# A third buffer for the exponentials of attended rows in a two-layer graph-attention and expert kernel

## What was changed

Columns 512 to 1023 of `a_rows`, which hold the second layer's attention vector until its weights are centred before the first group, become a third buffer for exponentials. Pairs are numbered through (4g + q) and take the buffers in turn, modulo 3. ScalarE waits for VectorE's L1416 of the pair three before. The two banks of attended rows, and all orders of work on all engines, stay.

```diff
         a_rows = carve(2 * 2 * D)
         junk = carve(D)
+        elu_e.append(a_rows[:, 2 * D:2 * D + 512])
...
             def exp_of_rows(L, g, q):
                 act.wait_ge(H_mm[L], at(4 * g + q + 1))
-                act.wait_ge(x_done[L], at(4 * g + q - 1))
-                A(elu_e[q % 2], bank[6 + q % 2][:], ACT.Exp, bias=plus_one[:]).then_inc(elu_exp[L], 1)
+                act.wait_ge(x_done[L], at(4 * g + q - 2))
+                A(elu_e[(4 * g + q) % 3], bank[6 + q % 2][:], ACT.Exp, bias=plus_one[:]).then_inc(elu_exp[L], 1)
...
-                stt(xs(t, 2), elu_e[q % 2], 1.0, xs(t, 2), ALU.min, ALU.add).then_inc(x_done[L], 1)
+                stt(xs(t, 2), elu_e[(4 * g + q) % 3], 1.0, xs(t, 2), ALU.min, ALU.add).then_inc(x_done[L], 1)
```

## The program it belongs to

```python
# x: (128, 64, 256) float32
x = x + _L0_gnn_ref(_layernorm(x), adj, L0_gnn_W, L0_gnn_a)
x = x + _L0_ffn_ref(_layernorm(x), ...)      # 8 experts, top 2, gelu, width 256
x = x + _L1_gnn_ref(_layernorm(x), adj, L1_gnn_W, L1_gnn_a)
x = x + _L1_ffn_ref(_layernorm(x), ...)      # 8 experts, top 2, relu, width 512

def _gnn_ref(h, adj, W, a):
    Wh = h @ W
    e = (Wh @ a1)[:, :, None] + (Wh @ a2)[:, None, :]     # layer 1: leaky, 0.2
    attention = softmax(where(adj > 0, e, -9e15), axis=-1)
    return elu(attention @ Wh)                             # elu(h) = max(h, 0) + min(exp(h), 1) - 1
```

## Baseline

| what | value |
|---|---|
| time, median of 3 runs | 1316.89 us |
| profiled execution: time, span | 1316.73 us, 1314.8 us |
| TensorE matmul busy | 1057.7 us (80%) |
| VectorE busy | 940.3 us (72%) |
| ScalarE busy | 549.4 us (42%) |
| GpSimd busy | 710.7 us (54%) |
| granted TensorE clock, mean | 0.888 |
| attention of layer 1, one group | about 24 us (VectorE busy 20.97 of 24.00 us between 618 and 642 us) |

### Profiler output for the unedited kernel

One profiled execution on the slowest core, in us unless ns is written; L12 is line 12 of the kernel. 1 busy time (PEld: TensorE's weight loads), 2 busy tenths in 40 slices (PEclk: granted clock), 3 DMA queues, 4 the chain that ended last, 5 costly groups with the idle time before them and its releaser, 6 DMA issues.

```text
span 1314.8 us, 31684 instructions
## 1 busy us (share of the span) xinstructions
PE 1057.7 (80%) x9408; PEld 887.6 (68%) x9409; DVE 940.3 (72%) x1888; ACT 549.4 (42%) x1231; POOL 710.7 (54%) x754
## 2 busy tenths in 40 slices
PE   6999765369999993568677487579999998899995
PEld 4777554258888882356465373368989987788984
DVE  4788888966777773568888788946677665566663
ACT  3666564912222221577887584112222322122221
POOL 4567667047666644778771281045543207677773
PEclk9999865569999997789998757689999999899998
DMA  9311233025555553336453554457776625444440
GB/s 285 77 49 41 81 113 128 1 65 170 167 166 161 170 149 125 92 101 182 143 153 81 143 194 123 24 146 220 207 216 191 162 82 147 122 134 130 143 142 25
DMA packets 126095, 172.53 MB, mean 131 GB/s; under 512 B 35109, under 2 KB 94000, under 8 KB 125744
## 3 DMA queue, kind: packets, MB, share of 16 engines
q0 software_dynamic: 28288, 83.03, 23.5%
q1 hardware_dynamic: 89504, 88.22, 21.2%
q10 hardware_dynamic: 8208, 0.07, 0.9%
HBM read 100.87 MB, written 71.44 MB: 131 GB/s over the span
## 4 chain that ended last, share of the span: by engine, by line
PE 47%; issue 19%; DVE 13%; POOL 12%; DMA 4%; ACT 3%; SPq 1%; POOLq 0%; DVEq 0%; ACTq 0%
PE bank L984 19%; PE bank L998 18%; PE bank L967 4%; POOL WREG L605 4%; PE bank L791 3%; DVE X L1329 2%; POOL X L688 2%; POOL WREG L653 2%; ACT b_bc L1057 2%; DVE arena L1675 1%; DVE stats L1319 1%; POOL out L705 1%; DVE X L1409 1%; DVE X L1416 1%; DVE arena L1676 1%
## 5 line engine op out<-in xcount | busy, mean ns | idle before, releaser
L1228 ACT ACTIVATE arena<-bank,b1T 128x256 f32<-128x256 f32 (+1 forms) x464 | 176.4, 458 | 508.6 <-PE bank L984 508.6
L998 PE MATMUL bank<-WREG,arena 128*128 x2544 | 300.8, 273 | 17.1 <-issue 12.2
L984 PE MATMUL bank<-arena,WREG 128*128 128x256 f16 (+1 forms) x2784 | 311.4, 266 | 2.7 <-DVE arena L1739 2.6
L998 PEld LDWEIGHTS bank<-WREG,arena 128*128 128x128 f16 x2544 | 245.9, 98 | 53.2 <-issue 23.9
L984 PEld LDWEIGHTS bank<-arena,WREG 128*128 x2784 | 252.3, 99 | 32.2 <-issue 3.8
L1745 DVE CAST arena<-arena 128x1024 f16<-128x1024 f32 (+1 forms) x140 | 81.7, 584 | 192.0 <-ACT arena L1228 191.9
L677 POOL DMA_INDIRECT arena<-split_tokens,gather_row x136 | 134.7, 991 | 123.6 <-DVE gather_row L1716 47.1
L791 PE MATMUL bank<-wg_sb,arena 128*128 128x258 f32 x512 | 139.6, 420 | 49.2 <-ACT arena L1030 41.4
L605 POOL DMA_INDIRECT WREG<-expert_outputs,pos_both x128 | 127.6, 997 | 63.8 <-issue 36.8
L688 POOL DMA_INDIRECT X<-token_rows,gather_row x72 | 73.5, 1021 | 158.2 <-DMA first_rows<-X 66.7
L791 PEld LDWEIGHTS bank<-wg_sb,arena 128*128 128x128 f32 x512 | 101.3, 207 | 73.0 <-ACT arena L1030 43.3
(11 more groups left out here) (213 smaller groups left out, 1496.9 us busy)
## 6 DMA issues: line engine op xcount, KB each, us to landing
first_rows<-X SPq DMA_DIRECT2D x72, 257.0 KB, 3.5
expert_outputs<-arena SPq DMA_DIRECT2D x68, 256.0 KB, 2.8
X<-in_x SPq DMA_DIRECT2D x16, 512.0 KB, 6.0
split_tokens<-WREG SPq DMA_DIRECT2D x16, 512.0 KB, 2.9
stage_w<-in_L_ffn_W SPq DMA_DIRECT2D x16, 512.0 KB, 4.5
token_rows<-X SPq DMA_DIRECT2D x8, 1024.0 KB, 6.8
token_rows<-WREG SPq DMA_DIRECT2D x16, 512.0 KB, 3.6
stage_w<-in_L_ffn_w SPq DMA_DIRECT2D x16, 256.0 KB, 2.7
```

The lines of the kernel that those rows point to most:

```text
L984: last = mm(hb, w1_at(L, ea, wh, kc, fc), tT[:, tb:tb + width], start=n == 0, stop=n == 3 * KC - 1)
L998: last = mm(ob[a], hsrc[:, h0:h0 + P], w2_at(L, e[a % len(e)], wh, fc), start=fc == 0 and n == 0, stop=fc == FC - 1 and n == 2)
L1228: ins = A(hid[:, h0:h0 + width], bank[2 + 2 * (u % 2) + fc // 2][:, b0:b0 + width], ACT.Gelu if L == 0 else ACT.Relu, bias=cut(b1T, ea * F ...
```

## Expected

The chain VectorE, ScalarE, next softmax was taken to bound second-layer groups: six give about 9 us at most; gathers cut four to 2 or 3 us, two keep about 1.3 and 2: 5.5 us, 1311.4 us, range 1307.0 to 1315.5.

## Measured

The kernel now needs 0.54% less time.

The kernel with three buffers took 1309.72 us (median of 5 runs, 1307.7 to 1311.5) against 1316.89 us for the kernel before, measured beside it (1313.26 to 1317.8): 7.2 us less, a ratio of 0.9946 with a 95% interval of 0.9933 to 0.9959. In the kernel after, every line behind the new one has a number higher by one: L1085 of before is L1086, L1409 is L1410, L1416 is L1417, L1389 is L1390, L1329 is L1330.

A forecast was written before the change was run, and what follows sets the result against it.

The forecast's parts named there:

- only the second layer's pair 2 would matter: ScalarE's exponentials: only pair 2 of second-layer groups waits for VectorE's buffer read; nothing expected of the first layer.
- all seven waits (22.0 us): Of 64 exponentials, 7 waited for VectorE's L1416, 22.0 us together, all taken as pair 2 of second-layer groups.
- VectorE would lose its wait of 0.82 us before the rows of pair 2, and about half of the 1.15 us before the next softmax: Second layer: the exponential begins 1.35 us earlier, so VectorE loses 0.82 us before L1409 and half of 1.15 us.
- a plain group: Second-layer group without the longer wait: 1.2 to 1.4 us won; about 2 us where the wait is longer.
- the gathers would cut what the first four groups win to 2 or 3 us: GpSimd's nearly gapless gathers come forward only some 1.5 us; at VectorE's gather wait (670.40 us) 2 or 3 us remain.
- at a worse moment: Shifted work meets GpSimd's or transfers' work badly; last TensorE-bound stage clocks slightly lower: could end at 1321 us; slower 0.05.
- the two groups behind the cut would keep about 1.3 and 2 us: Second layer, the two groups after the gather limit at 670.40 us: they keep gains of about 1.3 and 2 us.
- the gain would reach the end: Behind the attention everything hangs on its end, so the gain of 5.5 us should reach the kernel's end.

## Looking back

### Why the prediction was right

The forecast was 1311.4 us, 5.5 us less than before, in a range of 1307.0 to 1315.5; the kernel took 1309.72 us, 7.2 us less. The cause of the gain, outright: in the second layer ScalarE could not begin the exponential of pair 2 of a group until VectorE had read the buffer of pair 0, and VectorE read that only behind its additions of expert outputs; with a third buffer this wait, 17.8 us in six groups, was zero. With the old wait put back for that pair alone, and the three buffers and all other waits as changed, the kernel took 1316.98 us against 1316.56 us for the kernel before (ratio 1.0005, 0.999 to 1.002).

- **That only the second layer's pair 2 would matter** was right. All exponentials of the first layer had the new wait in the run just told of, and it gained nothing. The prediction took all seven waits (22.0 us) for pair 2 of the second layer; one of them, 4.2 us, lay in the first. The mean of the six is 3.0 us in place of 3.1, which moves nothing in the sum.
- **That VectorE would lose its wait of 0.82 us before the rows of pair 2, and about half of the 1.15 us before the next softmax,** was too little: both went whole. VectorE's idle time before the first fell from 13.4 to 6.8 us over the layer, that before the softmax from 7.9 to 1.0 us. The scaled scores, which ScalarE makes behind the exponential, came early enough to be there each time but one. This term was sized at 1.2 to 1.4 us a plain group and was about 2.0 us (0.82 + 1.15).
- **That the gathers would cut what the first four groups win to 2 or 3 us** is the step that failed, in its cause and not in its size. These groups had won 4.35 us by the fifth softmax of the layer, and at the addition where the prediction put the cut (670.40 us before, 669.34 us after) 2.63 us of it was left. But VectorE waited for no gather there. The gathers did come forward by no more than foretold, the one at 630.38 us by 1.53 us (76.09 us behind the first softmax before, 74.56 us after). VectorE still found them there, because it had just been held up itself: its five additions ahead of that place took 4.67 us in place of 2.32, beside GpSimd's subtraction for the weights.
- **What took the gathers' place** the prediction did not name beyond a remark on work meeting "at a worse moment": over the layer VectorE's additions of expert outputs took 54.5 us in place of 46.2 us beside that subtraction, and VectorE's busy time in the stretch rose by 6.3 us against 14.0 us of idle time saved; 14.0 - 6.3 = 7.7 us is what the trace gained. With the subtraction cut from 1024 to 128 columns (seven eighths of the low parts left out), the additions were short again (2.34 us in place of 4.67 for five) and the kernel with three buffers took 1305.42 us. There the gathers did come to bind: VectorE waited 12.2 us for them, against 7.6 us with the whole subtraction, and 1.90 us of that at the very addition where the prediction had put the cut. So the predicted limit exists, but lies behind the collisions.
- **That the two groups behind the cut would keep about 1.3 and 2 us** came near in the sum and not in the parts. From the cut to the next softmax 2.12 us were won (4.75 us in all by then), and in the sixth group 0.96 us (26.02 us before, 25.06 us after), where two subtractions in a row made five additions take 6.75 us in place of 5.03.
- **For the last two groups** the sum had no term, as ScalarE does not wait for VectorE there. In the traces they gave 2.0 us more (22.95 to 21.22 us and 23.41 to 23.13 us). A part of that may be TensorE's clock (below); what the rest is stays open.
- **That the gain would reach the end** was right: 7.7 us were won in the stretch and 7.2 us in the time.

So the place of the gain was foreseen, and the nearness of the sum is luck: waits sized too small, a loss of about the right size put down to the wrong cause, and a gain in the last two groups that was not foreseen left it near the truth.

### What to carry to other kernels

A buffer that is read late holds back not only its writer's next instruction but everything that stands behind it in the same engine's order: here a third buffer freed 0.82 us directly and 1.15 us more through the scores behind it. When waits between two engines are removed, look next at what a third engine does at the times to which they move: of 14.0 us of idle time saved, 6.3 us came back as longer instructions, which a list of waits doesn't show and the mean duration of a line does (540 to 626 ns for L1329). And a limit can be real and yet not bind: at the layer's fourth softmax VectorE had gained 3.47 us and the gathers beside it only 1.53 us, but VectorE was held up by the subtraction before it reached them, and only with the subtraction cut short did its wait for gathers grow, from 7.6 to 12.2 us.

### What the runs showed of the hardware

VectorE's additions with two inputs in SBUF stood all but still while GpSimd's subtraction ran. Five additions that took 2.18 us alone took 4.42 to 4.67 us beside one subtraction of 2.13 or 2.14 us, 2.24 to 2.49 us more, and 6.75 us beside two in a row (4.21 us), 4.57 us more. The subtraction took 2.12 to 2.15 us wherever it ran, so it was VectorE that was held up. VectorE's statistics, which read one tensor, took 2.71 us with the subtraction beside them and without. The Trainium skill, "SBUF — State Buffer", section "Who interferes with whom", says that a VectorE instruction with two SBUF inputs contends with a GpSimd instruction that reads SBUF, and that the port pair they share is an exclusive lock; the lengthenings here, about as long as the subtractions, agree.

TensorE's granted clock was low at the start of the projections in the seventh group, and for longer in the kernel before. Its timeline there (eight products take 1.9 to 2.0 us at the full clock):

```profile
707.53 3.81 PE L791 MATMUL bank<-wg_sb,arena 128*128 128x258 f32 x8 [4.41 <-ACT arena L1030]
...
711.98 2.78 PE L791 MATMUL bank<-wg_sb,arena 128*128 128x258 f32 x8
```

The same in the kernel after:

```profile
703.10 3.62 PE L792 MATMUL bank<-wg_sb,arena 128*128 128x258 f32 x8 [2.34 <-ACT arena L1031]
...
706.99 1.91 PE L792 MATMUL bank<-wg_sb,arena 128*128 128x258 f32 x8
```

The granted clock over these two sets was 0.57 before and 0.72 after, that is at 1.2 GHz (0.5) for a part and at 2.4 GHz (1.0) for the rest, with TensorE idle for 4.41 us and 2.34 us ahead of them. With pair 2's old wait put back it was 0.59 behind 4.77 us of idle time, and with three buffers and the short subtraction 0.71 behind 2.17 us. But with two buffers and the short subtraction TensorE was idle there for 2.97 us and had the full clock (1.00), so the length of that pause alone does not decide it, and what does stays open. The two sets ended 7.2 us after the first began in the kernel before and 5.8 us after it in the kernel after, so some 1.4 us of this group's 1.73 us may hang on the clock. It is not shown: in the run with the full clock over the two sets the group still took 22.83 us, and there the clock fell later, to 0.54 over 3.7 us ahead of the next softmax.
